# Rotation tables scaled tile by tile on GpSimd, a one-column exponential behind the gelus, and 64 keys in every product with V

### What does this kernel compute?

```python
def attn_layer(x, Wqkv, qs, ksc, Wo):          # x: 2 batches x 1024 tokens x 128
    q, k, v = split(x @ Wqkv)                  # 16 heads of 64
    q, k = l2norm(q) * qs, l2norm(k) * ksc
    q = q * cos * scale + rotate_half(q) * sin * scale
    k = k * cos / scale + rotate_half(k) * sin / scale
    out = local_attention(q, k, v)             # windows of 32 queries, keys of own and previous window
    return out @ Wo

def ffn_layer(x, g, bln, W1, b1, W2, b2):
    a, gate = split((layernorm(x) * g + bln) @ W1 + b1)
    return a * gelu(gate) @ W2 + b2

for i in range(6):
    x = attn_layer(shift_tokens(x), ...) + x
    x = ffn_layer(shift_tokens(x), ...) + x

x = x + 0.5 * macaron(layernorm(x))
x = x + linear_attention(layernorm(x))
x = x + 0.5 * macaron(layernorm(x))
...                                            # experts, attention, experts
```

### Which lines change?

Three things change. The rotation tables of one tile are multiplied by the scales on GpSimd at the end of a step, one product of 256 columns per tile, into one of two buffers; VectorE's eight products per layer go. The scales are loaded twice for that, once with their halves swapped. Behind the three gelus ScalarE computes an exponential of one column and waits for it. The products with V take 64 keys also in a batch's first window. A buffer of the later attention stage moves because the old table's memory is gone.

```diff
-        ropes = sb("ropes", [P, 4, TPB, DH])
+        ropes = [sb(f"ropes{i}", [P, 4, DH]) for i in range(2)]
...
+            for w, name in enumerate(("q_scale", "k_scale")):
+                f = W[name][of, :]
+                sp.dma_start(qks[:, i, 2 * w, :], f.partition_broadcast(P)).then_inc(s, 16)
+                sp.dma_start(qks[:, i, 2 * w + 1, 0:RH], f[RH:DH].partition_broadcast(P)).then_inc(s, 16)
+                sp.dma_start(qks[:, i, 2 * w + 1, RH:DH], f[0:RH].partition_broadcast(P)).then_inc(s, 16)
...
# TensorE, attend
-                                rows = WIN if w == 0 and starts_batch(n) else NWIN
                                 mm = pe.matmul(bank[OUT_BANK[e]][o0:o0 + DH, P * i + WIN * w:P * i + WIN * w + WIN],
-                                               v[r0:r0 + rows, w // 2, p, :],
-                                               pT[r0:r0 + rows, p, WIN * w:WIN * w + WIN],
+                                               v[r0:r0 + NWIN, w // 2, p, :],
+                                               pT[r0:r0 + NWIN, p, WIN * w:WIN * w + WIN],
...
# ScalarE, behind the three gelus of a group
+                    if s < NT:
+                        act.activation(warm[:, g % 2:g % 2 + 1], ones[:, :], ACT.Exp).then_inc(sem("exp_table"), 1)
+                        act.wait_ge(sem("exp_table"), (NG - 2) * c + g + 1)
...
# VectorE
-            def scale_ropes(layer):
-                dve.wait_ge(sem("attn_weights%d" % (layer % 2)), 16 * AW * (layer // 2 + 1))
-                for w in range(2):
-                    for tr in range(2):
-                        for i in range(2):
-                            o = ropes[:, 2 * w + tr, :, RH * i:RH * i + RH]
-                            f = qks[:, layer % 2, w, RH * (i ^ tr):RH * (i ^ tr) + RH]
-                            e = dve.tensor_tensor(o, rope[:, 2 * w + tr, :, RH * i:RH * i + RH],
-                                                  f.unsqueeze(1).broadcast_to([P, TPB, RH]), ALU.mult)
-                            e.then_inc(sem("ropes_scaled"), 1)
-                dve.wait_ge(sem("ropes_scaled"), 8 * (layer + 1))
...
# VectorE, rotate
+                if q == 0:
+                    dve.wait_ge(sem("ropes_scaled"), part(n, "ropes_scaled"))
...
-                    tab = ropes[:, 2 * w + tr, n % TPB, RH * i:RH * i + RH]
+                    tab = ropes[n % 2][:, 2 * w + tr, RH * i:RH * i + RH]
...
# GpSimd, called as scale_ropes(u + 1) at the end of step s, u = s + 2
+            def scale_ropes(n):
+                layer = DEPTH * c + n // TILES
+                if n % TILES == 0:
+                    pool.wait_ge(sem("attn_weights%d" % (layer % 2)), 16 * AW * (layer // 2 + 1))
+                if on(n - 2):
+                    pool.wait_ge(sem("turned"), part(n - 2, "turned", 3))
+                pool.tensor_tensor(ropes[n % 2][:, :, :], rope[:, :, n % TPB, :], qks[:, layer % 2, :, :],
+                                   ALU.mult).then_inc(sem("ropes_scaled"), 1)
```

More of the change, by code:

```diff
@@ L135, in build @@
         b1 = sb("b1", [P, 2, 6])
-        qks = sb("qks", [P, 2, 2, DH])
+        qks = sb("qks", [P, 2, 4, DH])
         xT = sb("xT", [P, BATCH, SEQ + 1])
@@ L188, in build @@
         ones = sb("ones", [P, 1])
+        warm = sb("warm", [P, 2])
         zden = sb("zden", [P, 4, 2])
@@ L297, in build @@
         zero_row = const[1:2, 384 + 4 * TPB * DH:384 + 4 * TPB * DH + HALF]
-        AW = 7
+        AW = 11
         def load_attention_weights(sp, layer):
@@ L307, in load_attention_weights @@
                     sp.dma_start(wo[i][r0:r0 + DH, 4 * e:4 * e + 4, :], rows[x, e, :, :, :]).then_inc(s, 16)
-            sp.dma_start(qks[:, i, 0, :], W["q_scale"][of, :].partition_broadcast(P)).then_inc(s, 16)
-            sp.dma_start(qks[:, i, 1, :], W["k_scale"][of, :].partition_broadcast(P)).then_inc(s, 16)
+            for w, name in enumerate(("q_scale", "k_scale")):
[3 more added lines that the diff above has]
+                sp.dma_start(qks[:, i, 2 * w + 1, RH:DH], f[0:RH].partition_broadcast(P)).then_inc(s, 16)
         UW = 12
@@ L724, in step @@
                     feed_forward(s)
-                if on(u) and u % TILES == 0:
-                    scale_ropes(DEPTH * c + u // TILES)
                 if on(t):
@@ L829, in step @@
                         sem("unit_offset"), 1)
+                if on(u + 1):
+                    scale_ropes(u + 1)
             for s in range(FIRST_STEP, FIRST_STEP + STEPS):
@@ L1167, in build @@
         at_oT = [gT[:, 0, :], gT[:, 1, :]]
-        at_o = flat(ropes[:, :, :, :]).rearrange("p (t f) -> p t f", f=D)
+        at_o = wqkv[1][:, 0:TILES * D].rearrange("p (t f) -> p t f", f=D)
         at_all = flat(rope[:, :, :, :])
```

### What does the profiler show before the change?

How to read it: one execution, slowest core, us unless ns; L and a number is a source line. 1 busy time by engine, 2 the same in 40 slices (tenths; PEclk the granted TensorE clock), 3 DMA queues, 4 the chain that set the end, 5 groups by cost and what they waited for, 6 DMA issues and landing times.

```text
span 4210.4 us, 151591 instructions
## 1 busy us (share of the span) xinstructions
PE 3890.2 (92%) x65521; PEld 2419.1 (57%) x65521; DVE 3375.6 (80%) x6704; ACT 2737.0 (65%) x4940; POOL 2092.4 (50%) x1202
## 2 busy tenths in 40 slices
PE   6999999999999998589999999999999986999985
PEld 3666666666666666456666666666666654333333
DVE  7988888888888888588888888888888875677735
ACT  4767767777677676167777676777767752366652
POOL 4756656566666665066566565665656630000000
PEclk9999999999999999799999999999999998699977
DMA  3112121121121211112121211212111110000000
GB/s 101 40 34 55 41 53 39 38 58 35 39 55 40 55 35 41 25 28 44 32 58 40 55 35 40 55 42 52 40 39 35 35 31 1 1 1 1 1 1 10
DMA packets 131142, 153.71 MB, mean 37 GB/s; under 512 B 67480, under 2 KB 90408, under 8 KB 128816
## 3 DMA queue, kind: packets, MB, share of 16 engines
q1 hardware_dynamic: 130480, 144.02, 15.0%
HBM read 35.93 MB, written 1.05 MB: 9 GB/s over the span
## 4 chain that ended last, share of the span: by engine, by line
PE 63%; DVE 24%; issue 7%; ACT 4%; POOL 0%; DVEq 0%; SPq 0%; POOLq 0%; DMA 0%; ACTq 0%
PE psum L377 10%; DVE turn L670 9%; PE psum L446 8%; PE psum L388 8%; PE psum L413 6%; DVE den L752 5%; PE psum L438 4%; DVE nmax L730 4%; PE psum L366 3%; PE psum L1292 3%; PE psum L459 3%; PE psum L1280 3%; PE psum L466 3%; PE psum L476 3%; PE psum L1282 2%
## 5 line engine op out<-in xcount | busy, mean ns | idle before, releaser
L670 DVE TENSOR_TENSOR turn<-psum,ropes 128x512 f32<-128x512 f32 x1536 | 938.7, 673 | 6.6 <-POOL qkr L801 4.2
L808 POOL TENSOR_TENSOR turn<-turn 128x1024 f32<-128x1024 f32 x384 | 903.5, 2374 | 25.5 <-DVE turn L670 25.5
L551 ACT ACTIVATE sq<-psum 128x512 f32<-128x512 f32 x768 | 456.0, 594 | 543.4 <-PE psum L366 543.4
L820 POOL TENSOR_TENSOR scratch<-scratch,rden 128x1024 f32<-128x1024 f32 x192 | 365.6, 1904 | 879.5 <-DVE rden L755 879.5
L366 PE MATMUL psum<-wqkv,xT 128*128 128x512 f32 x1536 | 771.8, 625 | 32.4 <-DVE turn L670 30.6
L801 POOL TENSOR_TENSOR qkr<-turn,rn 128x1024 f32<-128x1024 f32 x384 | 728.5, 1919 | 19.6 <-DVE rn L691 19.4
L388 PEld LDWEIGHTS psum<-ident,qkr 128*128 128x128 f32 x3072 | 334.9, 143 | 342.7 <-issue 160.9
L377 PE MATMUL psum<-wqkv,xT 128*64 128x512 f32 x1536 | 431.2, 641 | 62.7 <-DVE turn L670 50.7
L388 PE MATMUL psum<-ident,qkr 128*128 128x128 f32 x3072 | 473.0, 288 | 5.7 <-POOL qkr L801 5.1
L696 DVE TENSOR_REDUCE ss<-sq 128x16 f32<-128x1024 f32 x384 | 448.4, 1209 | 0.0
L425 PEld LDWEIGHTS psum<-scratch,Vs 64*64 64x64 f32 (+1 forms) x12288 | 326.5, 134 | 183.4 <-issue 181.1
(11 more groups left out here) (191 smaller groups left out, 6416.7 us busy)
## 6 DMA issues: line engine op xcount, KB each, us to landing
Vs<-V SPq DMA_DIRECT2D x384, 128.0 KB
Vs<-V SPq DMA_DIRECT2D x768, 64.0 KB
wqkv<-in_L_ffn_Wqkv_dram SPq DMA_DIRECT2D x12, 1536.0 KB
wo<-in_L_ffn_Wo_dram SPq DMA_DIRECT2D x48, 128.0 KB
zs<-Y SPq DMA_DIRECT2D x192, 31.8 KB
w<-in_L_ffn_W_dram SPq DMA_DIRECT2D x12, 341.0 KB
zs<-Y SPq DMA_DIRECT2D x168, 0.2 KB
w<-in_L_ffn_W_dram SPq DMA_DIRECT2D x12, 128.0 KB
```

What stands on the lines that cost most here:

```text
L551: act.activation(sq[:, q // 2, q % 2, :, :], bank[QK_BANK[q]][:, :].rearrange("p (h d) -> p h d", d=RH), ACT.Square).then_inc(sem("squared ...
L670: e = dve.tensor_tensor(dst, src, tab.unsqueeze(1).broadcast_to([P, HEADS, RH]), ALU.mult)
L808: pool.tensor_tensor(t1, t1, turn2[:, w, :, :, :].rearrange("p a h d -> p (a h d)"), ALU.add).then_inc(sem("added"), 1)
```

### How fast was the old version?

| what | value |
| --- | --- |
| time, median of 3 | 4202.99 us |
| profiled execution | 4212.23 us, span 4210.4 us, mean granted TensorE clock 0.955 |
| TensorE busy | 3890.2 us, 92% of the span |
| VectorE busy | 3375.6 us, 80% |
| ScalarE busy | 2737.0 us, 65% |
| GpSimd busy | 2092.4 us, 50% |
| chain that ended last | TensorE 63%, VectorE 24%, issue 7%, ScalarE 4% |
| table loads on ScalarE before line 573 (gelu) / line 585 (softmax) | 46 / 45, each 1283 ns |
| scaling of the rotation tables, line 654 on VectorE | 96 products, 49.2 us |

### What was expected?

The prediction took the macaron stages to be a lockstep of VectorE and TensorE, bounded by what delays VectorE. Gains of about 58 us and 38 us, 96 together, led to 4105 us, range 4085 to 4130.

### What happened to the run time?

Change in run time: -1.7%.

The changed kernel takes 4136.42 us (median of 4 runs, 4117.4 to 4144.42) against 4203.55 us: a ratio of 0.9833, 95% interval 0.9819 to 0.9848. It is 67 us faster, where 98 us were forecast, and it lies above the forecast range of 4085 to 4130 us. Runs of the kernel before lie within 3 us here, those of the changed one within 27 us; among 13 later runs of the kernel before two took 4222 and 4233 us.

A forecast was written before the change was run, and what follows sets the result against it.

The forecast's parts named there:

- The table scaling: Layer starts in the macaron stages: VectorE's eight table products delay the maxima and TensorE's clock falls; about 58 us gained.
- The exponential: Behind the gelus: the early table load spares VectorE's sums a wait; 0.87 us a step, 38 us in all.
- The 64 keys: Products with V in a batch's first window: next to no change, because TensorE waits for the rotations there.
- GpSimd's products: 192 products of 256 columns on GpSimd, 0.5 us each, off the path thanks to idle time before the normalisation.
- The two terms: Gains in the macaron stages: table scaling about 58 us and exponential 38 us, 96 us gained.
- the other side: Table product delays GpSimd's scaling of q and k every step: 115 us lost, 4222 us; chance of slower 0.02.

### Why was the prediction wrong?

The changed kernel is faster mainly because VectorE no longer scales the rotation tables at the start of each layer, which is worth 58 us. It missed the forecast mainly because of four small loads per layer that the prediction put at nothing and that cost 28 us.

**What made the kernel faster.** In the macaron stages VectorE no longer holds up the scores' maxima at the start of a layer, nor waits for the exponential's table. With the table scaling alone moved to GpSimd (and its loads kept out of the way) the kernel took 4148.19 us against 4206.14: 58 us. With the one-column exponential alone it took 4173.98 us against 4206.04: 32 us. With 64 keys in every product with V and nothing else it took 4206.3 us against 4206.14; behind the exponential the 64 keys are worth about 13 us, by the lengths of 22 steps. The sum is 103 us. With all three changes, and the loads out of the way, the kernel took 4101.36 us against 4206.04, 105 us. That the two agree so closely is in part luck: in the profiled execution the steps of the macaron stages give 100 us, and the stretch behind them was 15 us shorter for a reason not known.

**What took part of it back.** The changed kernel itself gained only 67 us. The scales are loaded in two more halves each, for q and for k, on the queue that also issues the DMAs that pair V's windows (they copy V so that the keys of a window lie together with those of the one before), and ahead of them. The kernel before with these four loads and nothing else took 4234.45 us against 4206.04, 28 us more. The changed kernel with all its scale loads issued behind the pairing took 4101.36 us, 35 us less than the 4136.42 us of the change; in the profiled executions 20.5 us of that difference lie in the nine steps that follow such loads. In the changed kernel these are each 0.8 to 6.8 us longer than in the kernel before, 26.2 us in all. TensorE waits there for the paired V, up to 2.6 us, and in four of the nine its clock falls behind the wait. These four make 20.0 of the 26.2 us, and their waits add up to 8.8 us. In one of them, of 24.1 us against 18.8 with the scale loads moved, the wait was 2.6 against 1.6 us, and the rest was the granted clock, which stood at 0.54 for ten microseconds in the one and at 1.00 in the other. The Trainium skill, page "DMA: Bandwidth & Descriptors", section "Queues, rings and completion order", says that each DMA engine consumes the descriptors of a ring in order. The traces fit that, though they do not tell the engines apart: in an ordinary step the last packets of the pairing ended 1.1 us after its last DMA had been issued, but behind 2 MB of weights (even with the scale loads out of the way) TensorE could start on the paired V only 5.9 us after it.

**The steps of the prediction, one by one.**

- The table scaling was put at 58 us: 3.7 us of late maxima and 1.8 us of fallen clock for each of ten layer starts, and 2 us for each of the two first layers. Measured alone it is 58 us; in the step times 36.6 us for the late maxima and 22.3 us in the steps behind them. The mechanism is right, though the fallen clock costs 2.2 and not 1.8 us, since the two pieces of the chain that the prediction compared do not cover all of it, and no gain of the first layers stands out.
- The exponential was put at 0.87 us in each of 44 steps, 38 us. It gives 1.0 us in half of them and 0.4 us in those behind a batch's first tile, 32 us alone. Where it gives 1.0 us, nothing is lost to the squares that it pushes back.
- The 64 keys were put at next to nothing, because TensorE waits for the rotations there. That holds for the kernel before, where 64 keys alone changed nothing. It does not hold for the changed one: once the table's wait was gone, TensorE's products of 32 keys bounded 22 steps, and 64 keys took about 13 us out of them. A term read from the old chain was applied to the new one. The two errors partly cancel: 45 us for both together against 38.
- GpSimd's products were put at 0.5 us each and off the path, with 115 us at stake if they were on it. They take 0.73 us, and they are off the path.
- The two terms, 58 and 38 us, give 4107 us and not the 4105 of the forecast; nothing hangs on that.
- **The step that failed** is one that the prediction left out: the diff loads six times where it loaded twice, on a queue that other work waits for. No term was made of it, neither in the sum nor on the other side, and it is 28 us. With the 7 us that the other two changes gave beyond the forecast, 4105 us becomes 4126; the measured median, 4136 us, lies 10 us above that, within its runs' spread.

**What stays open.** Why TensorE's clock fell behind some of these waits and not behind others. The runs of the changed kernel spread over 27 us, from a mean clock of 0.962 for the fastest to 0.953 for the slowest. Only one of them was profiled, so it is not shown where they differ: it may be in the nine steps, or behind the macaron stages, where the profiled executions of these kernels took 758 to 781 us from the last maxima to the end, with the clock at half for a longer or shorter stretch of the attention stage. That stretch follows none of the parts of the change in these profiles, and its cause was not tried. Nor was the larger weight loads' own share of the delay: 5.7 us remain in those steps with the scale loads moved.

### What carries over to other kernels?

Price every DMA that a diff adds by what stands behind it on its queue, not by its bytes: four loads of 16 KB a layer cost 28 us here, because the transfers behind them had little slack. When a wait goes, read again what lay under it: a term that is free in the old chain can bound the new one. And count a wait of TensorE together with the clock that may fall behind it: of the nine steps that waited here, the four in which it fell made three quarters of the loss.

### What did the runs show of the hardware that was not expected?

- The length of a wait of TensorE did not tell whether its clock fell. In the changed kernel the granted clock of the ten microseconds behind a wait was 0.66 after waits of 1.99, 2.04 and 2.17 us and 0.51 after one of 2.60 us, but 1.00 after waits of 2.03 and 2.30 us.
- Eight products of 32 keys in front of eight of 64 keys held TensorE 0.25 us instead of 0.14 us, and eight of 64 keys in front of eight of 32 held it 0.23 us: half the keys took longer, because each change between the two costs about 0.1 us.
- Two of the six scale loads of one layer took the issuing queue 0.63 and 0.95 us and the others 0.43 us each, whatever their 16 or 32 KB.
